# Routing one step earlier, with four slot scatters beside the output-weight burst

### What does this kernel compute?

```python
x = _layernorm(x + attn(x, Q, K, V, W))          # 16 heads, causal, softmax
logits = x_flat @ Wg                              # 8 experts
top_w, top_idx = jax.lax.top_k(softmax(logits), 2)
top_w = top_w / jnp.sum(top_w, axis=-1, keepdims=True)
combine = jnp.sum(one_hot(top_idx, 8) * top_w[..., None], axis=1)
hidden = silu(einsum('nc,ech->neh', x_flat, W1)) * einsum('nc,ech->neh', x_flat, W3)
out = einsum('ne,nec->nc', combine, einsum('neh,ehc->nec', hidden, W2))
x = _layernorm(x + out)
```

### What was edited?

The prefix counts and the assignment of slots move from step 12 of the trip to step 11, and the first scatters from step 13 to step 12, the step that has the output-weight burst in it. The value chunk of step 3 of each batch moves to step 4. The eight scatters, 3, 3 and 2 in steps 13 to 15, become 4, 1, 1 and 2 in steps 12 to 15. The routing's exponential on ScalarE, which belongs to the step of the second choice plus one (step 11), moves within that step from behind the copy of queries and keys to behind the first head's exponentials. The two choices stay in steps 9 and 10.

```diff
-    CHOOSE, ASSIGN, SCATTER = NP + 1, NP + 4, NP + 5
+    CHOOSE, ASSIGN, SCATTER = NP + 1, NP + 3, NP + 4
     VC = 4
-    V_AT = {2: 0, 3: 1, 5: 2, 6: 3}
-    SCATTERS = [(0, 3), (3, 6), (6, 8)]
+    V_AT = {2: 0, 4: 1, 5: 2, 6: 3}
+    SCATTERS = [(0, 4), (4, 5), (5, 6), (6, 8)]
...
         def step(at):
             if at.has(-1):
                 exps(at, 0)
+            if at.has_route(CHOOSE + 2):
+                act.wait_ge(gap_ready, at.trip() + 1)
+                wait(act, entry_ready, at.trip())
+                nc.scalar.activation(egap[:], gap[:], ACT.Exp).then_inc(egap_ready, 1)
             if at.has(-5):
                 y_copy(at, -5)
             aux_copy(at)
...
             if at.has(1):
                 qk_copy(at, 1)
-            if at.has_route(CHOOSE + 2):
-                act.wait_ge(gap_ready, at.trip() + 1)
-                wait(act, entry_ready, at.trip())
-                nc.scalar.activation(egap[:], gap[:], ACT.Exp).then_inc(egap_ready, 1)
```

### What did one profiled run look like?

One profiled execution on the slowest core, in us unless ns is written; L12 is line 12 of the kernel. 1 busy time (PEld: TensorE's weight loads), 2 busy tenths in 40 slices (PEclk: granted clock), 3 DMA queues, 4 the chain that ended last, 5 costly groups with the idle time before them and its releaser, 6 DMA issues. The chain is left out here.

```text
span 1648.3 us, 43468 instructions
## 1 busy us (share of the span) xinstructions
PE 1501.8 (91%) x11448; PEld 1223.0 (74%) x11448; DVE 902.7 (55%) x4033; ACT 1020.2 (62%) x3463; POOL 1020.1 (62%) x1662
## 2 busy tenths in 40 slices
PE   6999999999999999999999999989379999999960
PEld 4777877777787777777777787777268888888850
DVE  4666657566565656656575665756323333333327
ACT  6866666666666666656666665666046666666646
POOL 7856465665647566564756656565366666666644
PEclk9999999999999999999999999999589999999985
DMA  7100000000000000000000000000022232111126
GB/s 227 27 12 11 10 10 13 17 10 10 11 10 10 16 14 10 10 11 10 13 17 10 10 10 11 10 14 5 4 42 50 49 103 95 48 48 48 48 94 236
DMA packets 67620, 58.38 MB, mean 35 GB/s; under 512 B 30736, under 2 KB 56464, under 8 KB 67472
## 3 DMA queue, kind: packets, MB, share of 16 engines
q1 hardware_dynamic: 53136, 33.79, 7.4%
q0 software_dynamic: 13184, 18.85, 4.2%
q10 hardware_dynamic: 1152, 4.19, 0.6%
HBM read 38.49 MB, written 18.30 MB: 34 GB/s over the span
## 5 line engine op out<-in xcount | busy, mean ns | idle before, releaser
L387 POOL TENSOR_TENSOR p_sb<-p_sb,rinv 128x256 f32<-128x256 f32 (+1 forms) x1024 | 485.3, 505 | 388.3 <-DVE rinv L547 387.7
L588 DVE CUSTOM_DVE_ANT_0 psS<-psS,mask 128x256 f32<-128x256 f32 (+1 forms) x1024 | 336.4, 389 | 293.0 <-issue 221.0
L497 ACT ACTIVATE p_sb<-psS,nmax 128x256 f32<-128x256 f32 (+1 forms) x1024 | 421.5, 424 | 1.8 <-DVE nmax L588 1.8
L448 ACT ACTIVATE qk_sb<-psT 128x512 f32<-128x512 f32 x256 | 152.8, 597 | 276.5 <-PE psT L722 276.5
L554 DVE COPY pT_sb<-psPT 128x384 f32<-128x384 f32 x512 | 276.6, 545 | 23.1 <-PE psPT L745 23.1
L745 PE MATMUL psPT<-ident,p_sb 128*128 128x128 f32 x1536 | 239.8, 290 | 25.9 <-POOL p_sb L387 24.6
L734 PE MATMUL psS<-qk_sb 64*128 64x256 f32 (+1 forms) x2048 | 237.2, 349 | 5.6 <-ACT qk_sb L448 2.4
L734 PEld LDWEIGHTS psS<-qk_sb 64*128 64x128 f32 x2048 | 180.6, 186 | 78.3 <-ACT p_sb L497 36.9
L766 PE MATMUL psYZ<-pT_sb,v_sb 128*64 128x256 f32 (+1 forms) x2048 | 228.2, 344 | 0.5 <-ACT yT_sb L469 0.5
L497 ACT ACTIVATION_READ_ACCUMULATOR p_sb<-psS,nmax 128x1 f32 x1024 | 217.3, 212 | 0.0
L745 PEld LDWEIGHTS psPT<-ident,p_sb 128*128 128x128 f32 x1536 | 166.8, 143 | 68.0 <-POOL p_sb L387 30.1
(11 more groups left out here) (141 smaller groups left out, 2675.0 us busy)
## 6 DMA issues: line engine op xcount, KB each, us to landing
xT_raw<-in_xT SPq DMA_DIRECT2D x32, 128.0 KB, 2.1
x_res<-in_x SPq DMA_DIRECT2D x32, 128.0 KB, 2.2
w_raw<-in_w SPq DMA_DIRECT2D x16, 256.0 KB, 5.8
x<-x_cur SPq DMA_DIRECT2D x32, 128.0 KB, 1.9
x_all<-x SPq DMA_DIRECT2D x4, 1024.0 KB, 9.7
ya<-y SPq DMA_DIRECT2D x8, 512.0 KB, 4.4
yb<-y SPq DMA_DIRECT2D x8, 512.0 KB, 5.6
out<-o ACTq DMA_DIRECT2D x8, 512.0 KB, 3.1
```

The costliest lines, as they stand in the source:

```text
L387: last = nc.gpsimd.tensor_tensor(p[:, h, o:o + w], p[:, h, o:o + w], rinv[j][:, h, c:c + 1].to_broadcast([P, w]), ALU.mult)
L448: nc.scalar.activation(qk_sb[at.par(off)][:], T[:], ACT.Copy).then_inc(qk_ready, 1)
L497: nc.scalar.activation(p_sb[at.par(-1, PB)][:, h * PH + o:h * PH + o + w], S[j][:, h * BANK + o:h * BANK + o + w], ACT.Exp, bias=nmax[j][: ...
L588: nc.vector.tensor_tensor_reduce(out=s_ap, in0=s_ap, in1=mask[:, 2 * P - w:], scale=1.0, scalar=3.0e38, op0=ALU.add, op1=ALU.min, accum_ou ...
```

### How fast was the old version?

| | |
|---|---|
| median of 3 runs | 1654.8 us (1652.0 to 1654.94) |
| profiled execution | 1650.06 us, span 1648.3 us |
| TensorE matmuls busy | 1501.8 us, 91% |
| ScalarE busy | 1020.2 us, 62% |
| GpSimd busy | 1020.1 us, 62% |
| VectorE busy | 902.7 us, 55% |
| GpSimd scaling, L387 | 1024 x 505 ns |
| GpSimd slot scatters, L376 | 128 x 992 ns |

### What was predicted before the run?

TensorE was taken as the bound in the attention trips of 16 steps. Terms -2.6 + 2.25, some -0.35 us a routing over 15 routings, gave -5 us: 1650 us, range 1643 to 1659.

### Did it help?

The edit hardly moved the run time (-0.26%).

| | before | after |
|---|---|---|
| median of 20 runs | 1654.9 us (1651.79 to 1660.12) | 1651.76 us (1645.81 to 1653.99) |
| ratio, 95% interval | | 0.9974 [0.9965, 0.9983] |
| span of the profiled execution | 1648.3 us | 1648.0 us |

The change made the kernel 0.26% faster. The two profiled executions differ by only 0.3 us, so what they show is where time went and came from, not the net.

A forecast was written before the change was run, and what follows sets the result against it.

The forecast's parts named there:

- waits for GpSimd that go: Steps 13 and 14: TensorE's waits on GpSimd behind three slot scatters would vanish, 2.6 us a routing.
- a wait for the one-hot that comes: Prefix counts one step earlier: TensorE would stand still until the one-hot is cast, about 2.25 us once a routing.
- one delay added to it: Behind the 1.30 us wait: the second head's transposes held another 0.3 to 0.5 us by the scaling.
- Four scatters fit beside the burst: GpSimd idles 5.75 us beside the output weights' 3.84 us burst, so four scatters (5.2 us) just fit.
- The value chunk cost next to nothing to move: TensorE's value chunk was claimed only to change place; no cost was given.
- ScalarE's exponential: ScalarE's exponential, moved up, was claimed to hide in the wait for the one-hot, about 2.25 us.
- VectorE's assignment: VectorE's later assignment was claimed to have the output weights' 3.84 us burst to hide in.
- The slower way that was named: Lost time only 2.3 us, new wait 2.6: +0.3 us x 15, about 1659 us; chance of slower 0.19.

The follow-up runs named there:

- the second pair of profiled executions: The kernel before and the changed kernel, each run once more unchanged for a second profile: 1654.47 us and 1656.02 us.

### Why the prediction came out close, and where its steps were off

The prediction was 1650 us, range 1643 to 1659; measured were 1651.76 us against 1654.9 us before. It weighed two nearly equal terms, waits for GpSimd that go (2.6 us a routing) and a wait for the one-hot that comes (2.25 us), and forecast their small difference over 15 routings, 5 us. (The one-hot marks the chosen experts, and the prefix counts on TensorE read it.) The difference came out about right, but each term, measured alone, is 3.9 us. The two were taken too small by nearly the same amount, 1.3 and 1.6 us a routing, and that the errors cancelled was luck.

- **The main cause of the outcome: two costs of 3.9 us a routing, one removed and one added.** Removed are TensorE's waits for GpSimd, added is its wait for the one-hot, each with the slower work behind it. With only the scatters moved the kernel took 1600.15 us against 1658.27 us of the kernel before, 58 us less. With everything but the scatters moved (the counts, the slots, the value chunk and the exponential) it took 1716.49 us, 58 us more. With the whole change and the second choice made early enough that the counts need not wait, it took 1604.06 us: the wait for the one-hot costs the change some 48 to 51 us, 3.2 to 3.4 us a routing.
- **The wait for the one-hot: its length was right, its price was not.** Forecast were 2.25 us and the trace shows 2.25 us. The step that failed is the equation of wait and price: behind the wait TensorE's granted clock fell, and the work behind it took 4.73 us instead of 3.17 us, 1.56 us more. The trips show the same sum: about 67.7 us without waits (the scatters alone), 70.0 us with the wait and a full clock, 71.6 us with the clock down. Shortened to 0.75 us the wait left the clock at 1.00, and the kernel took 1609.26 us.
- **The waits for GpSimd: taken too small.** 2.6 us was read from the list of waits and from one delay added to it; the trips say 3.9 (71.7 against 67.7 or 67.8 us). A list of waits names the idle time alone. Behind the 1.30 us wait the six transposes took 1.82 us, as their second head still waited for its scaling and the clock was down, and then the rest of the step ran slowly (two rows of TensorE and one of GpSimd in the kernel before):

```profile
651.95 1.82 PE L745 MATMUL psPT<-ident,p_sb 128*128 128x128 f32 x6 [1.30 <-POOL p_sb L387]
653.41 0.56 PE L720 MATMUL psT<-xT_hi,wq_hi 128*128 128x256 f32 x1
```

```profile
650.91 1.90 POOL L387 TENSOR_TENSOR p_sb<-p_sb,rinv 128x256 f32<-128x256 f32 x4
```

A trip of the kernel before at a full clock took 71.5 us all the same, with four waits for the scaling instead of one: the queue of scatters and scalings set the length.

- **What held.** Four scatters fit beside the burst: they ended at 642.05 us and GpSimd then idled for 0.72 us before its next scaling. No wait of TensorE for GpSimd between 400 and 1150 us is left in the list. The value chunk cost next to nothing to move: with the scatters alone moved most trips take 67.7 or 67.8 us, and with all of the change but the wait 67.9 or 68.0 us. ScalarE's exponential began within the wait, at 626.12 us, and no wait for it stands in TensorE's list. VectorE's assignment was over at 632.00 us, before the burst began at 635.23 us.
- **The slower way that was named**, the old waits worth only 2.3 us and the new one 2.6, had both sizes too small in the same manner, and the kernel was not slower.
- **What stays open** is where the last 3 us lie. The middle trips of the first two profiles are equal within 0.05 us. The last prefix counts, at the end of attention, began at 1174.4 us in the changed kernel and at 1177.7 us in the kernel before, and 3.0 of these 3.3 us came behind the twelve middle trips. But in the second pair of profiled executions the changed kernel was 2.0 us later there (1180.3 against 1178.3 us). A trip in which the changed kernel keeps its full clock is 1.6 us shorter, and how many there are differs from one execution to the next; that this makes the medians' difference was not shown. Nor does a run show why the usual trips of the two kernels, made up so differently, agree so closely, or whether that is chance.

### What carries over to other kernels?

Before work is moved up in an engine's program order, look for the instruction that makes its input and ask when that ends: here the input came 2.25 us too late, and 58 us of gain became 3. A wait need not cost what the list of waits gives it: here 2.3 us of listed waits a routing were worth 3.9 us when their cause was removed. So compare the same work behind the wait and elsewhere, and the length of the whole turn of the loop with and without it. Move one thing at a time: here the scatters could start as soon as the slots were there, with no need to move the slots.

### What did the runs show of the hardware?

A wait of TensorE of 2.25 us, at the same place of each trip, was followed in nearly every trip by a stretch at a lower granted clock (0.66 in the mean of 5 us, between its levels of 1.2 and 2.4 GHz), at 1.6 us a trip; waits of 0.75 us at the same place were followed by none from 190 to 1090 us. In between the runs show both: in the kernel before, trips with a wait of 1.3 us occur with a lower clock (0.98 in the mean of the trip) and with a full one. The same share of lower clock cost the kernel before only 0.2 us a trip (71.7 against 71.5 us), because at a full clock TensorE waited longer for GpSimd (2.3 against 1.3 us): here a slow clock cost what the next wait did not take back.
